# Moving the input bands, the residual and the output in pieces of 128 KB, in a block-attention kernel on 8 cores

### What does this kernel compute?

```python
def _gn(v, G=32, eps=1e-5):              # group norm over groups of 4 channels, per image
    ...
def conv(x, w_in, b_in, w_out, b_out, pce):   # _L0_conv_ref
    # tokens = pixels, grouped in 4x4 blocks; 128 channels
    proj = xt @ w_in.T + b_in             # q, k, v: 8 heads of 32
    # k and v of a block: the 3x3 blocks around it (144 keys), zero-padded at the image's edge
    bias = pce[:, idx]                    # relative position, 16 queries x 144 keys
    amask = -(bias[None, None] + cut)     # cut = inf where the window leaves the image
    scores = jnp.einsum('bhvnqd,bhvnkd->bhvnqk', q, k) * scale + amask
    attn = jax.nn.softmax(scores, axis=-1)
    out = jnp.einsum('bhvnqk,bhvnkd->bhvnqd', attn, v)
    out = out @ w_out.T + b_out
    ...
x = x + conv(_gn(x), ...)                 # x: (2, 128, 256, 256) float32
```

### What was edited?

The first two bands of x are still loaded with one transfer each. The others come in 56 transfers of 128 KB, each issued four steps ahead of the step whose projection it feeds. The residual comes in 64 transfers of 128 KB, one for each pair, on even steps; the output leaves in 64 of 128 KB, one for each pair, on odd steps. Each kind has four semaphores ("lanes") that take turns. The buffers, the arithmetic and the order of the work on the computing engines stay.

```diff
--- before.py
+++ after.py
@@ -68,6 +68,8 @@
 PT_OWN, PT_SHARED = 10, 6
 WARM_UP, STAY_WARM = 40, 12
 AHEAD = 3
+LANES = 4
+LOADED_EARLY = 4
 EARLY = 2
 
 
@@ -156,8 +158,9 @@
         mean_ready, mean_seen, bias_ready = sem("mean_ready"), sem("mean_seen"), sem("bias_ready")
         out_bias_made, out_bias_ready = sem("out_bias_made"), sem("out_bias_ready")
         cleared_pool = sem("cleared_pool")
-        x_loaded, y_loaded = [[sem(f"{name}{b}") for b in range(2)] for name in ("x_loaded", "y_loaded")]
-        y_stored = sem("y_stored")
+        x_loaded = [sem(f"x_loaded{b}") for b in range(2)]
+        x_piece, y_loaded, y_stored = (
+            [sem(f"{name}{lane}") for lane in range(LANES)] for name in ("x_piece", "y_loaded", "y_stored"))
         xh_rounded, xh_split = sem("xh_rounded"), sem("xh_split")
         k_made, k_shifted, k_ready = sem("k_made"), sem("k_shifted"), sem("k_ready")
         q_made, q_biased, q_ready = sem("q_made"), sem("q_biased"), sem("q_ready")
@@ -209,6 +212,7 @@
 
 
 
+        LOAD_AT = {J - LOADED_EARLY: n for J, n in PIECE_AT.items() if n >= 2 * PIECES}
         STEPS = ALL_QUADS + 3
 
         def piece_seen(G, col):
@@ -230,24 +234,35 @@
 
         @block.sync
         def _(sp):
-            for produced in (*x_loaded, *y_loaded, y_stored, *v_placed, v_shifted):
+            for produced in (*x_loaded, *x_piece, *y_loaded, *y_stored, *v_placed, v_shifted):
                 sp.sem_inc(produced, START)
 
             def load_band(b):
 
-                if b >= 2:
-                    sp.wait_ge(xh_split, at(piece_number(b - 2, PIECES - 1) + 1))
-                sp.dma_start(x_band[:, b % 2], x[:, b]).then_inc(x_loaded[b % 2], 16)
-
-            def load_y(G):
-
-                sp.wait_ge(y_stored, at(16 * (G - 1)))
-                sp.dma_start(y_strip[:, G % 2], x_own[:, G]).then_inc(y_loaded[G % 2], 16)
-
-            def store_y(G, p0=0, p1=PAIRS):
-
-                sp.wait_ge(y_ready, at(G * PAIRS + p1))
-                sp.dma_start(out[:, G, p0:p1], y_strip[:, G % 2, p0:p1]).then_inc(y_stored, 16)
+                sp.dma_start(x_band[:, b], x[:, b]).then_inc(x_loaded[b], 16)
+
+            def load_piece(n):
+
+                b, k = band_and_piece(n)
+                sp.wait_ge(xh_split, at(piece_number(b - 2, k) + 1))
+                sp.wait_ge(x_piece[n % LANES], at(16 * ((n - 2 * PIECES) // LANES)))
+                sp.dma_start(x_band[:, b % 2, k], x[:, b, k]).then_inc(x_piece[n % LANES], 16)
+
+            def load_y(P):
+
+                G, t = divmod(P, PAIRS)
+                if G >= 2:
+
+                    sp.wait_ge(y_stored[P % LANES], at(16 * ((P - 2 * PAIRS) // LANES + 1)))
+                sp.wait_ge(y_loaded[P % LANES], at(16 * (P // LANES)))
+                sp.dma_start(y_strip[:, G % 2, t], x_own[:, G, t]).then_inc(y_loaded[P % LANES], 16)
+
+            def store_y(P):
+
+                G, t = divmod(P, PAIRS)
+                sp.wait_ge(y_ready, at(P + 1))
+                sp.wait_ge(y_stored[P % LANES], at(16 * (P // LANES)))
+                sp.dma_start(out[:, G, t], y_strip[:, G % 2, t]).then_inc(y_stored[P % LANES], 16)
 
             def place_v(n):
 
@@ -295,25 +310,21 @@
             for n in range(AHEAD):
                 place_v(n)
             for J in range(STEPS):
-                G, t = divmod(J, QUADS)
                 if J % 2 == 0 and 0 <= J // 2 - 2 < (STRIPS - 1) * PAIRS:
                     shift_v(J // 2 - 2)
-                if J in (0, 2):
+                if J % 2 == 0 and J < ALL_QUADS:
                     load_y(J // 2)
-                if J == QUADS - 5:
-                    load_band(2)
+                if J in LOAD_AT:
+                    load_piece(LOAD_AT[J])
                 if J in PIECE_AT:
                     place_v(PIECE_AT[J])
-                if t == 4 and 0 < G < STRIPS:
-                    store_y(G - 1)
-                if t == 7 and 0 < G < STRIPS - 1:
-                    load_y(G + 1)
-                if t == 12 and G + 3 < BANDS:
-                    load_band(G + 3)
-
-            store_y(STRIPS - 1, 0, PAIRS - 2)
-            store_y(STRIPS - 1, PAIRS - 2, PAIRS)
-            sp.wait_ge(y_stored, at(16 * (STRIPS + 1)))
+                if J % 2 == 1 and J >= 7:
+                    store_y((J - 7) // 2)
+
+            store_y(ALL_QUADS // 2 - 2)
+            store_y(ALL_QUADS // 2 - 1)
+            for lane in range(LANES):
+                sp.wait_ge(y_stored[lane], at(16 * (ALL_QUADS // 2 // LANES)))
 
         @block.tensor
         def _(pe):
@@ -720,7 +731,10 @@
 
             def round_x(n):
                 b, k = band_and_piece(n)
-                dve.wait_ge(x_loaded[b % 2], at(16 * (b // 2 + 1)))
+                if b < 2:
+                    dve.wait_ge(x_loaded[b], at(16))
+                else:
+                    dve.wait_ge(x_piece[n % LANES], at(16 * ((n - 2 * PIECES) // LANES + 1)))
 
                 dve.wait_ge(v_made, at(n - 1))
                 dve.wait_ge(q_made, at(n - 1))
@@ -774,9 +788,7 @@
 
             def residual(P):
                 G, t = divmod(P, PAIRS)
-                if t == 0:
-
-                    dve.wait_ge(y_loaded[G % 2], at(16 * (G // 2 + 1)))
+                dve.wait_ge(y_loaded[P % LANES], at(16 * (P // LANES + 1)))
                 dve.wait_ge(y_made, at(P + 1))
                 y = y_strip[:, G % 2, t]
                 nc.vector.scalar_tensor_tensor(out=y, in0=y_bank[:, 0:PAIR_TOKENS], scalar=b_out[:], in1=y,
```

### What does the profiler show before the change?

How to read it: one execution, slowest core, us unless ns; L and a number is a source line. 1 busy time by engine, 2 the same in 40 slices (tenths; PEclk the granted TensorE clock), 3 DMA queues, 4 the chain that set the end, 5 groups by cost and what they waited for, 6 DMA issues and landing times.

```text
span 855.9 us, 43193 instructions; the slowest of 8 cores (847.3 to 855.9 us)
## 1 busy us (share of the span) xinstructions
PE 727.2 (85%) x16600; PEld 598.2 (70%) x16600; DVE 709.2 (83%) x3304; ACT 699.7 (82%) x2658; POOL 636.5 (74%) x1706
## 2 busy tenths in 40 slices
PE   0000079999999899999999999999999999999996
PEld 0000067888878788888888788788888888888875
DVE  5677968888888788888888888788888888888884
ACT  0000018899899799999999999999999999999995
POOL 6150015766778688888988888888888888888883
PEclk9999999999999999999999999999999999999999
DMA  8999955224323232333233323332333233223101
GB/s 257 321 330 333 322 155 165 57 60 116 105 51 108 86 101 56 102 101 100 56 102 103 101 57 101 92 101 52 105 102 90 65 105 102 53 53 92 30 17 51
DMA packets 44588, 97.45 MB, mean 114 GB/s; under 512 B 10208, under 2 KB 29152, under 8 KB 41312
## 3 DMA queue, kind: packets, MB, share of 16 engines
q1 hardware_dynamic: 42528, 94.54, 37.6%
q10 hardware_dynamic: 1856, 0.15, 0.2%
HBM read 52.18 MB, written 8.39 MB: 71 GB/s over the span
## 4 chain that ended last, share of the span: by engine, by line
PE 80%; issue 9%; DMA 3%; ACT 2%; ACTq 2%; POOL 2%; DVE 1%; POOLq 0%; DVEq 0%
PE s_bank L399 19%; PE t_bank L419 17%; PE o_bank L447 15%; PE kq_bank L349 12%; PE th_bank L419 6%; PE v_bank L374 6%; PE y_bank L459 5%; ACTq L501 2%; DMA bias_raw<-pce_d 2%; ACT probs L543 1%; POOL bias_all L610 1%; DMA bias_raw<-bias_raw 1%; ACT pt_sb L551 1%; DVE probs L752 0%; DVE o_parts L772 0%
## 5 line engine op out<-in xcount | busy, mean ns | idle before, releaser
L649 POOL TENSOR_SCALAR probs<-probs,inv_sum 128x144 f32<-128x144 f32 x1024 | 374.7, 385 | 95.1 <-DVE inv_sum L761 95.1
L543 ACT ACTIVATE probs<-probs,minus_max 128x144 f32<-128x144 f32 x1024 | 410.0, 408 | 0.5 <-DVE minus_max L752 0.4
L752 DVE CUSTOM_DVE_ANT_0 probs<-s_bank,bias_all 128x144 f32<-128x144 f32 x1024 | 253.2, 302 | 69.1 <-PE s_bank L399 66.5
L638 POOL TENSOR_TENSOR q_diag<-q_all,head_mask 128x128 f32<-128x128 f32 x512 | 200.8, 423 | 22.7 <-ACT q_all L532 22.7
L419 PE MATMUL t_bank<-ident,probs 128*128 128x128 f32 x1024 | 209.9, 287 | 5.9 <-DVE pt_sb L768 2.5
L543 ACT ACTIVATION_READ_ACCUMULATOR probs<-probs,minus_max 128x1 f32 x1024 | 199.0, 194 | 0.0
L399 PE MATMUL s_bank<-k_all,q_diag 64*32 64x144 f32 x8192 | 187.2, 289 | 7.1 <-issue 3.1
L768 DVE COPY pt_sb<-t_bank 128x512 f32<-128x512 f32 x256 | 174.9, 683 | 3.2 <-PE t_bank L419 3.2
L419 PEld LDWEIGHTS t_bank<-ident,probs 128*128 128x128 f32 x1024 | 115.8, 141 | 64.4 <-issue 48.7
L551 ACT ACTIVATE pt_sb<-th_bank 64x512 f32<-64x512 f32 x256 | 151.0, 590 | 10.0 <-PE t_bank L419 8.3
L399 PEld LDWEIGHTS s_bank<-k_all,q_diag 64*32 64x32 f32 x8192 | 110.4, 106 | 51.0 <-issue 29.6
(11 more groups left out here) (57 smaller groups left out, 691.3 us busy)
## 6 DMA issues: line engine op xcount, KB each, us to landing
k_all<-x_image_d SPq DMA_DIRECT2D x64, 512.0 KB, 11.4
v_all<-v_stage SPq DMA_DIRECT2D x288, 64.0 KB, 2.1
v_all<-v_all SPq DMA_DIRECT2D x98, 128.0 KB, 2.5
x_band<-x_d SPq DMA_DIRECT2D x9, 1024.0 KB, 5.8
y_strip<-x_own_d SPq DMA_DIRECT2D x8, 1024.0 KB, 6.3
out_d<-y_strip SPq DMA_DIRECT2D x7, 1024.0 KB, 5.1
v_all<-v_all SPq DMA_DIRECT2D x14, 160.0 KB, 2.7
out_d<-y_strip SPq DMA_DIRECT2D x1, 768.0 KB, 3.9
```

Source lines behind the costliest of these rows:

```text
L543: nc.scalar.activation(w, w, ACT.Exp, bias=minus_max[:, J % 2, n:n + 1], scale=-1.0, accum_out=row_sum[:, J % 2, n:n + 1]).then_inc(exp_do ...
L638: ins = nc.gpsimd.tensor_tensor(q_diag[:, J % 2, g, r].rearrange("p i (h q) -> p h i q", h=2), q.unsqueeze(1).to_broadcast([PARTS, 2, 4, QB]),
L649: nc.gpsimd.tensor_scalar(w, w, inv_sum[:, J % 2, n:n + 1], 1.0, ALU.mult, ALU.mult).then_inc(normed, 1)
L752: nc.vector.tensor_tensor_reduce(out=window(J % 2, i, r), in0=s_bank[r][:, WIN_KEYS * (i % 2):WIN_KEYS * (i % 2 + 1)].rearrange("p (c k) - ...
```

### How long did it take before?

| what | value |
|---|---|
| time, median of 3 runs | 855.79 us (855.75 to 857.23) |
| time of the profiled execution | 857.73 us |
| span of the profiled execution, slowest core (core 2) | 855.9 us |
| spans of the 8 cores | 847.3 to 855.9 us |
| busy: TensorE / VectorE / ScalarE / GpSimd | 727.2 / 709.2 / 699.7 / 636.5 us |
| x and residual: transfers of 1 MB | 9 and 8 |
| output: transfers | 7 of 1 MB, 1 of 768 KB, 1 of 256 KB |
| issue to landing, median | x 5.8 us, residual 6.3 us, output 5.1 us |

### Did it help?

Run time went down by 0.52%.

The changed kernel took 852.12 us (median of 10 runs, 851.18 to 853.44), the kernel before 856.45 us in the same comparison: a ratio of 0.9948 (95% interval 0.9935 to 0.9961) or 0.52% less, about 4.4 us.

What follows compares the result with a forecast made beforehand. TensorE was taken to bound the kernel from the first projections to the last output. 855.8 - 1.1 (issue waits) - 0.1 (smaller last store) = 854.6 us, with SyncE's added issues counted as nothing; range 851.8 to 857.0 us.

Steps and rivals of the forecast that it cites:

- the arithmetic is not shortened: First projections to last output: TensorE bounds, pairs take 10.73 us, all busy; the same bytes in pieces cannot shorten the arithmetic.
- TensorE's waits between 170 and 835 us: On the slowest core, TensorE was said to be idle for little more than the 4.5 us put down to issue.
- The mechanism of the gain: Between first projections and last output: TensorE may wait for instructions behind a 1 MB burst, which 128 KB pieces break up.
- The issue waits of 4.5 us: Sum of TensorE's issue waits on the slowest core, 170 to 835 us; sign that it may wait for instructions.
- a pair of 11.32 us: Pair in which a band of x is issued at 484.60 us, 0.59 us over the usual pair; sign of longer pairs.
- a quarter of the 4.5 us: Credit for TensorE's issue waits, about 1.1 us, as most large transfers pass without such a pause.
- The end: After the last residual addition at 853.46 us, the last store carries 128 KB in place of 256 KB, worth 0.1 us.
- SyncE's added issues: Three more issues per step pair at 0.58 us each, 1.74 us in 10.73 us; counted as nothing, SyncE mostly waits.
- The way to a slower kernel: First strip: added issues delay placing of values, 0.3 us in each of 16 quads, 860.6 us; slower by over 0.2%: 0.08.

### Why the prediction held, and which of its terms was too small

The prediction was 854.6 us within 851.8 to 857.0, with "within 0.2%" as the likelier outcome (0.54 against 0.38 for faster). The measured time is 852.12 us, inside the range but close to its lower end; the kernel became faster by 0.52% (interval 0.39 to 0.65%), so the outcome held likelier did not come. Forecast were 1.2 us less, measured about 4.4 us less.

**The cause.** TensorE's instructions come by DMA, in blocks of 16 KB, beside the data. In the kernel before, a block that was due while 1 MB of residual, input or output was passing started only when the last of it was through: on the slowest core at 281.89 us, when the residual's last packet ended. TensorE stood still from 281.89 to 284.61 us. With pieces that do not pile up the blocks come in time: waits of TensorE put down to issue (those in which it waits for nothing else that the profile shows) of 0.9 to 4.7 us per core became 0 to 0.4 us. With all this traffic left out behind the first strip, the stretch from the first to the last pair took 690.8 us, with the change 691.1 us, before 694.1 us.

**That the arithmetic is not shortened** was right. A usual pair took 10.72 us before, and after the change 10.73 to 10.75 us on seven cores and 10.79 us on the slowest; no wait of TensorE was put down to a transfer of x, the residual or the output. The gain is not in the transfers' own latency. (TensorE's waits between 170 and 835 us were said to be little more than the 4.5 us put down to issue; they were 7.4 us, the rest on VectorE and ScalarE and a small further one on issue. The sum does not use this.)

**The mechanism of the gain**, instructions held up behind a burst of 1 MB, was named ahead of the result, as a condition ("if part of them is"), from two signs. The issue waits of 4.5 us were a true sign. The other, a pair of 11.32 us in which a band of x was issued at 484.60 us, was misread: the instruction block behind that pair's delay had landed at 484.18 us, and the same instructions took 11.32 to 11.44 us on three of eight cores of a kernel that loads no such band.

**Its size was the step that failed.** Only a quarter of the 4.5 us was credited, 1.1 us, because most large transfers pass without a pause. The argument does not hold: the 4.5 us are the sum of the pauses that did happen, and the transfers that pass without one are not in it. All of it went. Over the eight cores the issue waits of the whole run fell from 2.9 to 0.1 us on average and the spans by 3.1 us in the profiled executions, nearly three times the credit. The slowest core, which sets the time, had the most to lose: its issue waits went from 4.7 to 0.3 us, and the 1.5 us that the lower clock behind its pause of 2.71 us cost were not in the sum at all, though that clock could be read in the trace of before. Its stretch from the first to the last pair went from 699.3 to 692.8 us (another core after the change), its span from 855.9 to 850.5 us.

**The end**: 0.1 us was forecast for the smaller last store, 0.3 us measured (2.4 to 2.1 us from issue to end on the slowest cores of the profiled executions). The direction was right, the term small.

**SyncE's added issues** were counted as nothing, and from the first to the last pair so they are on average: the kernel with the pieces is within 0.3 us of the one with none of this traffic. The way to a slower kernel was that the added issues delay the placing of the values and TensorE waits for them in the first strip. It did not come about: the first seven pairs took 92.8 us before and after.

**What decides is how much is queued at once**, as far as these runs tell. In rows of 1 KB but one transfer of 1 MB the kernel took 1.0034 of the time before; in two transfers of 512 KB back to back 1.0016; in four of 256 KB 0.9960; in eight of 128 KB at the same places 0.9933. Rows of 8 KB, 16 channels per step, gave 0.9967. So neither the row length nor the spreading over steps in itself is the cause; eight issues pace 1 MB over 5.0 us, more slowly than the 3.4 to 4.4 us in which its packets went through at once, and so the queue stays short: a piece landed 2.2 to 2.8 us after its issue, 1 MB after 5.1 to 6.3 us.

The Trainium skill, "DMA: Bandwidth & Descriptors", section "Queues, rings and completion order", states that each DMA engine takes turns between the queues it has work for, and switches only at packet boundaries, with 9 to 17 descriptors typical in a packet and 64 as a ceiling. In the kernel before, 1 MB is 8 rows for each of 16 engines, and the block waited for all of them; that fits a packet of the typical size. With rows of 1 KB an engine's share of 1 MB is 64 rows, the page's ceiling and more than the typical packet, and more blocks were late, not fewer (80 against 43 over 2 us late). And had the turn come after each transfer, two transfers of 512 KB should have halved the wait; 35 blocks were still over 2 us late. The profile does not show where such a packet begins or ends, so that a block waits for what was queued ahead of it is the reading that fits these runs best, not one that they prove.

**Left open.** Why some late blocks cost a pause and others, as late, none: that depends on how far ahead TensorE's next instructions are held, which no record shows. Of the 4.4 us, the larger part is on every core: the mean span of the eight cores was 851.8 and 851.0 us in two sets of executions of the kernel before (22 and 14) and 847.6 us in ten of the change. The rest is that the slowest core stood 3.5 to 3.7 us above the mean before and stands 2.7 us above it now. What keeps one core behind after the change is not explained: core 5 is the slowest in 6 of 10 executions (849.6 us on average, the others 846.7 to 848.2), its usual pair is 0.06 us longer, and its chain of waits runs through ScalarE. With eight pieces back to back no core was singled out in this way.

### What carries over to other kernels?

When a chain of waits shows "issue" on an engine that is otherwise always busy, look at the instruction packets beside the data traffic: a transfer of 1 MB that is itself far off the critical path can hold up the next 16 KB of instructions, and each pause of the bounding engine is lost time; its clock may fall behind one as well. Do not discount such waits by the number of transfers that pass unharmed; take their sum as the size of the prize (here 2.9 us per core of issue waits, and spans 3.1 us shorter), and add what the clock cost. A long stretch beside a large transfer is no sign by itself: look whether the instruction block behind it came late. The remedy is to keep the queue short: pieces of 128 KB, spread out or issued one after the other, did it, while halves of 512 KB or shorter rows in one transfer did nothing or harm.

### What did the runs show of the hardware that was not expected?

- Behind a pause of TensorE of 2.71 us the granted clock fell to its lower level for some 3 us (0.69 and 0.52 in the windows), with groups of six matmuls at 1.28 us in place of 0.72 us. The length of the pause alone did not decide it: in the other kernels the clock fell at pauses of 1.78, 1.95, 2.33, 2.87, 2.88, 3.17 and 3.71 us, and stayed at 1.00 at pauses of 1.38, 1.39, 1.43, 1.81 and 2.07 us.
- The time that SyncE takes to issue a transfer (eight in 5.0 us) acted as a brake that helped: with 128 KB per issue most instruction blocks got through, with 512 KB per issue they did not.
- TensorE went on 1.25 to 1.52 us after its late block had landed, at each of its 13 pauses over 1.3 us; the two blocks behind the long pauses of the slowest core of before took 0.96 and 1.40 us to arrive, so a pause ends well after the queue is free.
- A block did not get in among the packets of a 1 MB transfer: of 158 that started during one, 2 did so in its middle and 129 at its end.
